# Low halves of Wq, Wk and the first xr on VectorE; M's first group waits piece by piece; four blocks' sums behind the first mixing

**Trace summary.** One profiled execution on the slowest core, in us unless ns is written; L12 is line 12 of the kernel. 1 busy time (PEld: TensorE's weight loads), 2 busy tenths in 40 slices (PEclk: granted clock), 3 DMA queues, 4 the chain that ended last, 5 costly groups with the idle time before them and its releaser, 6 DMA issues.

```text
span 3263.0 us, 41546 instructions; the slowest of 8 cores (3257.2 to 3263.0 us)
## 1 busy us (share of the span) xinstructions
PE 3232.5 (99%) x15354; PEld 1499.7 (46%) x15354; DVE 1083.8 (33%) x1803; ACT 694.7 (21%) x1266; POOL 729.3 (22%) x622
## 2 busy tenths in 40 slices
PE   8999999999999999999999999999999999999999
PEld 3444444444444444444444444444444444444444
DVE  7644433331232232231222232236515324334230
ACT  3211111111222222222222222222222122221220
POOL 3136200000231221131121131114314223133140
PEclk9999999999999999999999999999999999999999
DMA  5479644435454546355465445544112012011011
GB/s 164 125 193 283 201 126 123 123 97 200 151 137 102 150 102 148 103 149 136 114 160 133 134 105 127 140 118 147 64 39 78 26 52 78 13 65 60 18 52 39
DMA packets 287175, 373.61 MB, mean 114 GB/s; under 512 B 216320, under 2 KB 216576, under 8 KB 284416
## 3 DMA queue, kind: packets, MB, share of 16 engines
q1 hardware_dynamic: 240464, 203.14, 23.8%
q10 hardware_dynamic: 28656, 102.79, 10.2%
q0 software_dynamic: 17856, 65.02, 6.3%
HBM read 223.04 MB, written 96.47 MB: 98 GB/s over the span
## 4 chain that ended last, share of the span: by engine, by line
PE 96%; DVEq 1%; DVE 1%; DMA 1%; POOL 0%; issue 0%; ACT 0%; ACTq 0%; SPq 0%; POOLq 0%
PE ps L627 7%; PE ps L631 7%; PE ps L629 7%; PE ps L688 7%; PE ps L689 7%; PE ps L690 7%; PE ps L791 7%; PE ps L790 7%; PE ps L792 7%; PE ps L643 3%; PE ps L662 3%; PE ps L659 3%; PE ps L645 3%; PE ps L647 3%; PE ps L656 3%; PE ps L742 3%
## 5 line engine op out<-in xcount | busy, mean ns | idle before, releaser
L688 PE MATMUL ps<-V,pT 128*128 128x512 bf16 x1056 | 400.2, 379 | 0.0
L689 PE MATMUL ps<-V,pT 128*128 128x512 bf16 x1056 | 400.2, 379 | 0.0
L690 PE MATMUL ps<-V,pT 128*128 128x512 bf16 x1056 | 400.2, 379 | 0.0
L1438 POOL TENSOR_TENSOR phl<-p_sb,phl 128x512 bf16<-128x512 f32 (+2 forms) x144 | 160.8, 1117 | 1051.9 <-ACT phl L1277 1051.9
L1256 ACT ACTIVATE a_sb<-ps,s_r 128x512 f32<-128x512 f32 (+2 forms) x144 | 93.8, 652 | 873.7 <-PE ps L631 873.7
L1029 DVE SCALAR_TENSOR_TENSOR o_sb<-o_sb,s_al,ps 128x1024 f32<-128x1024 f32 x112 | 143.4, 1280 | 323.1 <-PE ps L690 323.1
L1003 DVE TENSOR_SCALAR_CACHE_REDUCE js<-a_sb,s_nm 128x512 f32<-128x512 f32 (+2 forms) x112 | 77.9, 695 | 396.6 <-ACT a_sb L1256 392.1
L629 PE MATMUL ps<-K,t_od 128*128 128x512 bf16 (+3 forms) x576 | 209.6, 366 | 0.0
L631 PE MATMUL ps<-K,t_od 128*128 128x512 bf16 (+3 forms) x576 | 209.6, 366 | 0.0
L627 PE MATMUL ps<-K,t_od 128*128 128x512 bf16 (+3 forms) x576 | 209.6, 366 | 0.0
L742 PE MATMUL ps<-xk,wk 128*128 128x512 bf16 x512 | 195.9, 383 | 7.8 <-POOL xk L1463 7.8
(11 more groups left out here) (177 smaller groups left out, 5175.8 us busy)
## 6 DMA issues: line engine op xcount, KB each, us to landing
V<-vd ACTq DMA_DIRECT2D x88, 512.0 KB, 5.1
K<-kd ACTq DMA_DIRECT2D x84, 512.0 KB, 5.4
xa<-x SPq DMA_DIRECT2D x32, 512.0 KB, 16.9
kd<-yT SPq DMA_DIRECT2D x8, 2048.0 KB, 16.4
td<-tS SPq DMA_DIRECT2D x8, 2048.0 KB, 8.9
vd<-vS SPq DMA_DIRECT2D x32, 512.0 KB, 4.3
xb<-x POOLq DMA_DIRECT2D x32, 512.0 KB, 5.6
x1d<-o_sb POOLq DMA_DIRECT2D x32, 512.0 KB, 3.1
```

The source lines that it names most:

```text
L688: e.matmul(o, ph, vh, start=(kb == 0), stop=False)
L689: e.matmul(o, ph, vl, start=False, stop=False)
L690: mm = e.matmul(o, pl, vh, start=False, stop=last)
```

**Old kernel.**

| what | before |
|---|---|
| time, three runs, us | 3263.8, 3719.69, 3801.99 |
| profiled execution: own time, span of its slowest core, us | 3264.57, 3263.0 |
| spans of the 8 cores, us | 3257.2 to 3263.0 |
| PE busy, us (share) | 3232.5 (99%) |
| DVE, ACT, POOL busy, us | 1083.8, 694.7, 729.3 |
| share of the chain that ended last: PE, DVE with its queue, DMA | 96%, 2%, 1% |
| `x1d<-o_sb` store, 512 KB, median from issue to landing, us | 3.1 |

**Reference program.**

```python
# attention on h = layernorm(x)
q = h @ Wq.T + bq;  k = h @ Wk.T + bk;  v = h @ Wv.T + bv
scores = (q @ k.T) / 32
masked = where(causal, abs(scores), -inf)        # scores * sign(scores)
x1 = x + softmax(masked) @ v @ Wo.T + bo
# channel mixing on h = layernorm(x1); h_prev is h moved down by one token
xr = mu_r * h + (1 - mu_r) * h_prev
xk = mu_k * h + (1 - mu_k) * h_prev
out = x1 + sigmoid(xr @ W_r.T) * (relu(xk @ W_k.T) ** 2 @ W_v.T)
```

**Modification.** The low half of each piece of Wk is made by VectorE, in `pair`, straight after that of Wq, with a semaphore of its own; GpSimd makes those of Wo alone. ScalarE does a tiny copy ahead of the first piece. M's first group waits for its pieces k by k. In the first mixing the low half of `xr` is made by VectorE (`first_rl`) and no longer by GpSimd, and the last four output blocks are finished after all eight chunks of the mixing, on VectorE and on GpSimd, and no longer between chunks 2 to 5.

```diff
--- before.py
+++ after.py
@@ -183,8 +183,10 @@
     c_b = sem("c_b")
     q_ld = [sem(f"q_ld{i}") for i in range(16)]
     w_ld = [sem(f"w_ld{i}") for i in range(4)]
+    w_wm = sem("w_wm")
     w_h = sem("w_h")
     w_lv = sem("w_lv")
+    w_lk = sem("w_lk")
     w_lg = sem("w_lg")
     w_acc = sem("w_acc")
     w_spl = sem("w_spl")
@@ -237,6 +239,7 @@
     ac_rh = sem("ac_rh")
     gp_kl = sem("gp_kl")
     gp_rl = sem("gp_rl")
+    dv_rl = sem("dv_rl")
     pe_k = sem("pe_k")
     ac_relu = sem("ac_relu")
     ac_sq = sem("ac_sq")
@@ -397,7 +400,7 @@
             if p >= 20:
                 e.wait_ge(w_h, p - 3)
                 e.wait_ge(w_acc, (p - 4) // 2 + 1)
-                e.wait_ge(w_lg, (p - 4) // 2 + (p - 4) % 2)
+                e.wait_ge(w_lg, (p - 4) // 2 + (p - 4) % 2 - 8)
             e.dma_start(out=stg[p % 4].ap(),
                         in_=rows(W_NAMES[2 + p % 2], p // 2 - 8)
                         ).then_inc(w_ld[p % 4], 16)
@@ -542,7 +545,7 @@
         for k in range(NCH):
             e.wait_ge(w_h, 2 * k + 2)
             e.wait_ge(w_lv, k + 1)
-            e.wait_ge(w_lg, k + 1)
+            e.wait_ge(w_lk, k + 1)
             for g in range(8):
                 m, h = g // 2, g % 2
                 e.matmul(bank(g), w24(w_hi[0], k, m * 128, 128),
@@ -557,11 +560,13 @@
                 if k == NCH - 1:
                     mm.then_inc(pe_g, 1)
 
-        def product(g, lh, ll, rh, rl, m, h):
+        def product(g, lh, ll, rh, rl, m, h, ready=None):
 
 
             e.wait_ge(ps_free, g - 7)
             for k in range(NCH):
+                if ready:
+                    ready(k)
                 e.matmul(bank(g), w24(lh, k, m * 128, 128),
                          w24(rh, k, h * 512, 512), start=(k == 0), stop=False)
                 e.matmul(bank(g), w24(lh, k, m * 128, 128),
@@ -574,12 +579,16 @@
         for g in range(8, 16):
             product(g, w_hi[0], w_lo[0], w_hi[1], w_lo[1], g // 2, g % 2)
 
-        e.wait_ge(w_h, 32)
-        e.wait_ge(w_lv, 16)
-        e.wait_ge(w_lg, 16)
+        def piece_in(k):
+
+            e.wait_ge(w_h, 18 + 2 * k)
+            e.wait_ge(w_lv, 9 + k)
+            e.wait_ge(w_lg, 1 + k)
+
         e.wait_ge(c_ld, 16 * 8)
         for i in range(16):
-            product(g_m(i), w_hi[2], w_lo[2], w_hi[3], w_lo[3], i // 2, i % 2)
+            product(g_m(i), w_hi[2], w_lo[2], w_hi[3], w_lo[3], i // 2, i % 2,
+                    piece_in if i == 0 else None)
             if i == 3:
 
                 e.wait_ge(w_spl, 3)
@@ -796,7 +805,10 @@
             if u == 0:
                 e.wait_ge(fw_ld[1], 32)
             e.wait_ge(ac_rh, 8 * (u + 1))
-            e.wait_ge(gp_rl, 8 * (u + 1))
+            if u == 0:
+                e.wait_ge(dv_rl, 8)
+            else:
+                e.wait_ge(gp_rl, 8 * u)
             for i in range(8):
                 bank_ready(c_u(u) + 8 + i)
                 by_token(c_u(u) + 8 + i, xr, f_w[1], i, pe_r)
@@ -820,6 +832,7 @@
             if kk < 8:
                 s0, s1 = stq[p], stq[p + 1]
                 e.wait_ge(q_ld[p], 16)
+                e.wait_ge(q_ld[p + 1], 16)
             else:
                 s0, s1 = stg[p % 4], stg[(p + 1) % 4]
                 e.wait_ge(w_ld[p % 4], 16 * (p // 4 - 3))
@@ -828,7 +841,10 @@
                             w24(w_hi[t], k, 0, 1024), op=OP.subtract
                             ).then_inc(w_lv, 1)
             if kk < 8:
-                e.wait_ge(q_ld[p + 1], 16)
+                e.wait_ge(w_h, p + 2)
+                e.tensor_tensor(w24(w_lo[1], k, 0, 1024), s1.ap(),
+                                w24(w_hi[1], k, 0, 1024), op=OP.subtract
+                                ).then_inc(w_lk, 1)
             else:
                 e.wait_ge(w_ld[(p + 1) % 4], 16 * (p // 4 - 3))
             if kk == 0:
@@ -872,6 +888,7 @@
             m, h = g // 2, g % 2
             lo_of(g, w24(a_lo, m, h * 512, 512), w24(a_hi, m, h * 512, 512))
 
+        e.memset(s_li.ap(), 1.0).then_inc(w_wm, 1)
         for kk in range(8):
             pair(kk)
         a_evict(0)
@@ -1071,6 +1088,14 @@
                         y_lo(u + 2, b - 1)
                     ln_norm(u + 2, b)
 
+        def first_rl(c):
+
+            e.wait_ge(ac_rh, c + 1)
+            e.tensor_tensor(hl(xr, c, 4096, 0, 512), xrf.ap(),
+                            hl(xr, c, 0, 0, 512), op=OP.subtract
+                            ).then_inc(dv_rl, 1)
+            e.drain()
+
         def mix(u, c):
             n = 8 * u + c
             e.drain()
@@ -1088,8 +1113,10 @@
             e.scalar_tensor_tensor(xkf.ap(), dif.ap(), c_muk.ap()[:, c:c + 1],
                                    y2T.ap()[:, 0:512], op0=OP.mult, op1=OP.add
                                    ).then_inc(dv_mk, 1)
-            if n >= 1:
-                e.wait_ge(gp_rl, n)
+            if n >= 9:
+                e.wait_ge(gp_rl, n - 8)
+            elif 1 <= n < 8:
+                first_rl(n - 1)
             e.scalar_tensor_tensor(xrf.ap(), dif.ap(), c_mur.ap()[:, c:c + 1],
                                    y2T.ap()[:, 0:512], op0=OP.mult, op1=OP.add
                                    ).then_inc(dv_mr, 1)
@@ -1113,8 +1140,9 @@
 
         for c in range(2, NCH):
             mix(0, c)
-            if c < 6:
-                finished(NI - 6 + c)
+        first_rl(7)
+        for n in range(4):
+            finished(NI - 4 + n)
         for u in range(NU):
             for mo in range(NCH):
                 e.wait_ge(ac_sq, 8 * u + mo + 1)
@@ -1178,6 +1206,9 @@
         for dst, src in ((c_bk, bkf), (c_bq, bqf), (c_bv, bvf)):
             e.dma_start(out=dst.ap(), in_=src.ap()).then_inc(c_b, 16)
 
+        e.wait_ge(w_wm, 1)
+        e.copy(s_al.ap()[:, 0:4], s_li.ap())
+
         def piece(p):
             kk, side = p // 2, p % 2
             if p < 16:
@@ -1186,7 +1217,6 @@
                 e.wait_ge(w_ld[p % 4], 16 * (p // 4 - 3))
             if p == 16:
                 e.wait_ge(w_acc, 8)
-                e.wait_ge(w_lg, 8)
             e.copy(w24(w_hi[2 * (kk // 8) + side], kk % 8, 0, 1024),
                    (stq[p] if p < 16 else stg[p % 4]).ap()).then_inc(w_h, 1)
 
@@ -1217,7 +1247,7 @@
 
             if u == 0 and b == 0:
                 e.wait_ge(w_lv, 16)
-                e.wait_ge(w_lg, 16)
+                e.wait_ge(w_lg, 8)
                 e.wait_ge(w_acc, 16)
             if u > 0 and b == 0:
                 e.wait_ge(y_t[(u - 1) % 2], 64 * ((u - 1) // 2 + 1))
@@ -1375,13 +1405,11 @@
 
 
     def gpsimd_prog(e):
-        for kk in range(16):
+        for kk in range(8, 16):
             p = 2 * kk + 1
-            t = 1 if kk < 8 else 3
             e.wait_ge(w_h, p + 1)
-            e.tensor_tensor(w24(w_lo[t], kk % 8, 0, 1024),
-                            (stq[p] if kk < 8 else stg[p % 4]).ap(),
-                            w24(w_hi[t], kk % 8, 0, 1024), op=OP.subtract
+            e.tensor_tensor(w24(w_lo[3], kk % 8, 0, 1024), stg[p % 4].ap(),
+                            w24(w_hi[3], kk % 8, 0, 1024), op=OP.subtract
                             ).then_inc(w_lg, 1)
 
 
@@ -1463,6 +1491,8 @@
             e.tensor_tensor(hl(xk, c, 4096, 0, 512), xkf.ap(),
                             hl(xk, c, 0, 0, 512), op=OP.subtract
                             ).then_inc(gp_kl, 1)
+            if u == 0:
+                return
             e.wait_ge(ac_rh, n + 1)
             e.tensor_tensor(hl(xr, c, 4096, 0, 512), xrf.ap(),
                             hl(xr, c, 0, 0, 512), op=OP.subtract
@@ -1470,8 +1500,8 @@
 
         for c in range(NCH):
             mix_lo(0, c)
-            if 2 <= c < 6:
-                finish(epi_no[NI - 6 + c])
+        for n in range(4):
+            finish(epi_no[NI - 4 + n])
         for u in range(NU):
             for mo in range(NCH):
                 e.wait_ge(dv_k2, 8 * u + mo + 1)
```

**Forecast.** TensorE was taken to bound the kernel, with matmuls busy 3232.5 of 3263.0 us. From 3263.8 us, 7 gained at the start and about nothing net from the mixing gave about 3257 us, range 3246 to 3268.

**Effect.** The kernel now needs 0.62% more time.

The changed kernel takes 3283.25 us (median). Against the kernel before, whose comparable runs gave 3262.5 and 3263.8 us, the ratio is 1.0062 with a 95% interval of 1.004 to 1.0083: about 20 us slower. (In some executions of either kernel whole dies run at a lower clock for long; the comparisons leave those out, and the median of all runs of before, 3537.6 us, has no use here.)

What follows compares the result with a forecast made beforehand.

Steps and rivals of the forecast that it cites:

- The start: At the kernel's start: an earlier first matmul and the waits on Wq's low half and M gone, 7 us gained.
- the three terms: At the start: first matmul about 1.5 us earlier, 3.1 us on Wq's low half and M's 2.4 us wait gone.
- The mixing: First mixing: 7.8 us of waits mostly go, 11 with slow matmuls; about 10 us return before the xr groups; net nothing.
- The step that failed: Before the first group with xr: TensorE waits about 10 us anew, slow matmuls behind it; net of the mixing about nothing.
- a mixing that gains 8 or loses 10: The first mixing's net, taken as about nothing, may gain 8 or lose 10 us; given as the reason for the range.
- The strongest way to the other side: Stores delay the next tokens' load; relus slip past the xr groups' end: about 3270 us; chance of slower 0.02.

**Why the prediction was wrong.**

It forecast 3257 us in a range of 3246 to 3268, 7 less than before; the kernel takes 3283, 20 more.

**Main cause of the outcome.** The late finish of the last output blocks makes TensorE wait 9.7 us for the first relu, ahead of the first group with `xr`. From 6 us after it restarted behind this wait, the slowest cores of the traced execution ran for some 162 us at a granted clock of 0.81, between its levels of 1.2 and 2.4 GHz. That is 28 us: cores 2 to 7 ended at 3280 to 3282 us, cores 0 and 1 of the same execution, which had the same wait and a clock of 1.00, at 3252 and 3253. Without that stretch the change is a small gain: with three short copies added ahead of the first relu, so that TensorE waits 11.8 instead of 9.7 us, no stretch came, and the kernel took about 3258 us, ratio 0.9987 (0.9975 to 1.0), in another set of runs.

**The start, forecast as 7 us gained: right in kind, somewhat small.** The low halves of Wk go to VectorE, and the sums on VectorE no longer run beside GpSimd. The forecast took 1.5 us for an earlier first matmul, 3.1 for the waits on Wq's low half and 2.4 for the wait of M's first group. The traces of core 7 show 12.77 to 11.3 us for the first matmul and both waits gone; the first matmul of the tokens' product came at 181.9 instead of 189.9 us on core 0 and at 181.5 instead of 191.9 on core 7. That is 8.0 and 10.4 us: on core 7 the three terms came to 7.0 as forecast, and the slow matmuls (0.63 us each) that had followed two of those waits, which the forecast's sum left out, went too. With the last blocks' finish put back between the chunks and the rest of the change kept, the kernel took 3253.55 us, ratio 0.9957 (0.9926 to 0.9988).

**The mixing, forecast as about nothing: right in its waits, and in its net where no stretch came.** The argument was that 11 us of waits and slow matmuls go, and that about 10 come back, since the last store would land late, the first relu waits for the stores and the first xr group for the relu. Measured: the mixing's waits fell from 7.8 to 0.8 us, the new one is 9.7 us, at that place and with those releasers. With the mixing part alone in the kernel before, TensorE stopped at 2268.7 us on the slowest core and restarted at 2278.4, where the forecast had 2268 and 10 us more, and the ratio was 1.0008 (0.9995 to 1.0021).

**The step that failed** is the price of that new wait: "so it waits about 10 us anew, with slow matmuls behind it", and from there a net of nothing. The slow matmuls got no figure of their own; 11 us gone against 10 back leaves them about 1. On cores 0 and 1 they cost 1.7 and 2.8 us (3.5 and 5.7 us at half the clock). On the others the clock rose to 1.00 as well, held there for some 3 to 5 us (on core 7 from 2272.3 to 2275.4) and then fell to 0.81 for 162 us: 28 us that the sum put at nothing. The range had no room for it; even its own bounds don't add up, as a mixing that gains 8 or loses 10 around 3257 gives 3249 to 3267. The forecast took the granted clock of the profile of before, 0.997 to 0.999 on all cores, as given for any arrangement of the same matmuls.

The Trainium skill (page "TensorE: Matmul & The Clock Gate", section "Seeing it yourself") tells of a peak-current limiter that takes the clock of a whole die to 13/16, which is 0.81. The level agrees with the trace. The extent doesn't: cores 0 and 1 stayed at 1.00 while cores 2 and 3 of their die were at 0.81, and in the kernel before all eight cores ran dense matmuls at a mean clock of 0.997 to 0.999 for 3260 us; the measurement decides.

**What is shown and what isn't.** Shown, by the cores of one execution against each other: the stretch's place, its cost, and that it makes the measured loss. Not shown is what sets it off, the wait included. It followed the wait in the traced execution, and in each of the five comparable ones two to six cores lost the same 25 to 30 us. Without the wait (the blocks finished between the chunks again, 3253.55 us) or with it filled by 48 repeated matmuls (3257.12 us, clock 0.999 to 1.00 in all but one run) the loss was absent, which would fit. But it was absent too where the wait stood: with the mixing part alone (wait 9.7 us, 3263.7 to 3265.4 us), in the kernel before with a wait of 9.5 to 11.2 us there (3274.73 us), the same with the 7 MB of loads at the restart (3277.14 us), the same again with a wait of 8.1 to 9.8 us (3274.83 us), in the changed kernel with these loads held back (first wait 9.7 us, 3282.52 us with a second wait of 24.2), and in the changed kernel with its wait 2.1 us longer. And one run each of the kernel before (3297.42 us) and of the one with the wait filled (3296.69 us) had a mean clock of 0.985 to 0.987 on two cores without it. Two rivals are left that no run separates. The changed kernel wasn't run beside any of these kernels, and its own chip isn't on record, so it may be its chip or its hour. And in the changed kernel the eight cores restart within 2.0 us of each other, each by its own span, while they are 3.2 to 6.6 us apart in the kernels with the wait and without the stretch, but for the one with the longer wait (1.4 us). The condition stays open.

**The strongest way to the other side** was named as a second delay: the stores also hold the next tokens' load back, and the relus behind it might slip, for about 3270 us. That delay exists: once the first relu no longer waited for the stores, TensorE waited 11.2 us at the seventh xr group, for a relu that stood behind the loaded tokens' statistics. The changed kernel, which has the first wait, shows no second one, so it did not set the time.

**What to carry to other kernels.**

Work moved out of a dense stage lands in front of whatever waits for its result. Follow its last store to every engine that waits on it before counting the gain: here 7 us of waits in the mixing came back as 9.7 us, and with that one out of the way another of 11.2 us stood there.

Look at the spans and the granted clock of all cores before any line of the profile. Here one core's waits told of a gain, and its matmul count per 70 us (278 against 339) told of the loss. Where TensorE is 99% busy, two tenths of its clock over 160 us (28 us) outweigh all the waits that are left (21.8 us). The kernel that keeps the early parts of this change and leaves out the one that opens the long wait took 3253.55 us and was the fastest of all that were run, whatever starts the stretch.

**What the runs showed of the hardware.**

In the traced execution of the changed kernel the granted clock stood at 0.81 for some 162 us on cores 2 to 7, with matmuls of 128x512 starting every 0.262 us instead of 0.2155, while cores 0 and 1 kept 1.00. Both cores of a pair fell within 0.3 us of each other. Over its five comparable executions two to six cores lost 25 to 30 us, never one core of a pair alone, and the other pairs had a mean clock of 0.998. Two versions of one kernel that differ by 2.1 us of wait at that place differed by 25 us in time, measured in different sets.

On VectorE, four operations of 128x1024 with GpSimd at rest take 5.05 us a round; three took 7.6 to 9.2 us with GpSimd working beside them and 3.85 us without.
